# Attention prologues: gathers and combinations per token tile, value rows zeroed on ScalarE, roots ahead of further gathers, a bias on VectorE

## The edit

- All three attentions: gathers go out tile by tile (both k of one tile, then the next), with one semaphore per buffer and tile; `combine` starts a tile once its own rows have landed.
- Latent and sparse: only sequence 0 is gathered at the start. Sequence 1 follows GpSimd's root of sequence 0, sequences 2 and 3 follow the root of sequence 1, and then one sequence per root.
- Latent and decay: `vz` is zeroed by ScalarE (a copy with scale 0) in place of a GpSimd memset. Latent: `combine(0)` and `normalise(0)` move ahead of small vector work on biases.
- Sparse: `match` and `Qbd` are set after the last root in place of the first; the sample list waits only for an `iota` that now comes first.
- Decay: the bias `borow` is added to `h` by VectorE after each `normalise`, no longer by GpSimd.
- Routed expert stages: ScalarE loads its table for Exp ahead of the wait for the last stores.

```diff
@@ tiled_experts, ScalarE @@
                 store(N - 1)
+                a.preload_act_table(ACT.Exp)
                 for p in range(2):
                     a.wait_ge(stored[p], 16 * ((N + 1 - p) // 2))
-                a.preload_act_table(ACT.Exp)
@@ all three attentions: GpSimd's gather and VectorE's combine @@
-                    for k in range(K):
-                        for t in range(ST):
+                    for t in range(ST):
+                        for k in range(K):
...
-                            ).then_inc(came[b % 2], 16)
+                            ).then_inc(came[b % 2][t], 16)
...
-                    v.wait_ge(came[b % 2], 16 * K * ST * (b // 2 + 1))
-                    for k in range(K):
-                        for t in range(ST):
-                            j = b * ST + t
+                    for t in range(ST):
+                        j = b * ST + t
+                        v.wait_ge(came[b % 2][t], 16 * K * (b // 2 + 1))
+                        for k in range(K):
                             v.scalar_tensor_tensor(sh.h[:, j, :], gathered[b % 2][:, k * ST + t, :],
                                                    sh.weight[:, j + k * NT:j + k * NT + 1], sh.h[:, j, :], ALU.mult, ALU.add)
-                        v.drain()
-                    v.drain().then_inc(added, 1)
+                            last = v.drain()
+                    last.then_inc(added, 1)
@@ sparse_attention, GpSimd @@
+                g.iota(tok[:], ...).then_inc(tok_ready, 1)
                 gather(0)
-                g.iota(tok[:], ...)
...
-                gather(1)
                 for b in range(B):
                     rstd_of(g, sh, mv, rstd, var, rst, b + 1)
-                    if b + 2 < B:
-                        g.wait_ge(added, b + 1)
-                        gather(b + 2)
-                    if b == 0:
+                    for ahead in ((1,) if b == 0 else (2, 3) if b == 1 else (b + 2,)):
+                        if ahead < B:
+                            if ahead >= 2:
+                                g.wait_ge(added, ahead - 1)
+                            gather(ahead)
+                    if b == B - 1:
                         g.memset(match[:], 1.0)
                         g.memset(Qbd[:], 0.0)
@@ sparse_attention, VectorE @@
-                v.wait_ge(consts, 1)
+                v.wait_ge(tok_ready, 1)
                 v.tensor_copy(idx_f[:], idx_i[:])
@@ decay_attention, GpSimd @@
                 gather(0)
                 gather(1)
-                g.memset(vz[:], 0.0).then_inc(zeroed, 1)
                 for b in range(B):
                     rstd_of(g, sh, mv, rstd, var, rst, b + 1)
...
-                    g.wait_ge(bo_ready, 1)
-                    g.wait_ge(xn_ready, b + 1)
-                    g.tensor_tensor(sh.h[...], sh.h[...], bc(borow[:], [P, ST, D]), ALU.add).then_inc(biased, 1)
@@ decay_attention, ScalarE @@
+                a.activation(vz[:] as [P, 48, P], bc(sh.ones[:], ...), ACT.Copy, scale=0.0)
+                a.drain()
@@ decay_attention, VectorE @@
                     normalise(b)
+                    v.tensor_tensor(sh.h[...], sh.h[...], bc(borow[:], [P, ST, D]), ALU.add).then_inc(biased, 1)
                     if b >= 1:
                         odd_queries(b - 1)
@@ latent_attention, GpSimd (the loop over b as in sparse_attention) @@
                 gather(0)
-                gather(1)
                 g.memset(mask[:], 0.0)
-                g.memset(vz[:], 0.0)
                 g.drain()
@@ latent_attention, ScalarE @@
+                def clear_values(first, last):
+                    for b in range(first, last):
+                        a.activation(vz[:, b] as [P, 8, P], bc(sh.ones[:], ...), ACT.Copy, scale=0.0)
+
+                clear_values(0, 3)
                 for i, (n, w) in enumerate((("q", Wql), ("k", Wkl))):
+                    if i == 1:
+                        clear_values(3, 5)
                     for m in range(DC):
                         a.wait_ge(fold_ps, 2 * i + m + 1)
                         a.copy(w[:, m, :], p_fold[n][m][:]).then_inc(fold_ready, 1)
+                clear_values(5, B)
+                a.drain()
@@ latent_attention, VectorE @@
                 v.tensor_copy(bd_vo[:], p_vo).then_inc(vo_ready, 1)
+                combine(0)
                 v.wait_ge(small_ps, 1)
...
+                normalise(0)
                 v.wait_ge(bo_ps, 1)
                 v.tensor_tensor(borow[:], p_bo, bo[:], ALU.add).then_inc(bo_ready, 1)
-                combine(0)
-                normalise(0)
```

More of the change, by code:

```diff
@@ L1445, in sparse_attention @@
         p_c, p_out = pair(6), pair(7)
-        came = [sem(f"gathered{p}") for p in range(2)]
+        came = [[sem(f"gathered{p}_{t}") for t in range(ST)] for p in range(2)]
         (consts, pick_ready, added, var, rst, xn_ready, turned, xT_ready, xs_ps, xs_ready, q_ps, q_ready, ks_ps, kd_ready,
@@ L1457, in sparse_attention @@
                              "c_ps", "c_ready", "out_ps", "out_read"))
-        biased = sem("biased")
+        biased, tok_ready = sem("biased"), sem("tok_ready")
         with nc.Block() as block:
@@ L1469, in gather @@
                                 in_offset=bass.IndirectOffsetOnAxis(ap=sh.back[:, j:j + 1].bitcast(U32), axis=0)
-                            ).then_inc(came[b % 2], 16)
+                            ).then_inc(came[b % 2][t], 16)
+                g.iota(tok[:], [[P, ST]], base=0, channel_multiplier=1, allow_small_or_imprecise_dtypes=True).then_inc(tok_ready, 1)
                 gather(0)
-                g.iota(tok[:], [[P, ST]], base=0, channel_multiplier=1, allow_small_or_imprecise_dtypes=True)
                 g.iota(count[:], [[1, SAMPLES]], base=1, channel_multiplier=0, allow_small_or_imprecise_dtypes=True)
@@ L1774, in _ @@
                 for b in range(B):
+                    if b == 0:
+                        v.wait_ge(consts, 1)
                     if b + 1 < B:
@@ L1899, in decay_attention @@
         p_s, p_t, p_c, p_x = [pair(r) for r in range(R)], [bank[4], bank[5]], pair(6), pair(7)
-        came = [sem(f"gathered{p}") for p in range(2)]
-        (consts, bo_ps, bo_ready, biased, zeroed, added, var, rst, xn_ready, turned, xT_ready, q_ps, qe_ready, qo_ready, k_ps,
+        came = [[sem(f"gathered{p}_{t}") for t in range(ST)] for p in range(2)]
+        (consts, bo_ps, bo_ready, biased, added, var, rst, xn_ready, turned, xT_ready, q_ps, qe_ready, qo_ready, k_ps,
          k_ready, v_ps, v_ready) = (sem(n) for n in (
-             "consts", "bo_ps", "bo_ready", "biased", "zeroed", "added", "var", "rst", "xn_ready", "turned", "xT_ready", "q_ps",
+             "consts", "bo_ps", "bo_ready", "biased", "added", "var", "rst", "xn_ready", "turned", "xT_ready", "q_ps",
              "qe_ready", "qo_ready", "k_ps", "k_ready", "v_ps", "v_ready"))
@@ L1942, in _ @@
                         gather(b + 2)
-                    g.wait_ge(bo_ready, 1)
-                    g.wait_ge(xn_ready, b + 1)
-                    g.tensor_tensor(sh.h[:, b * ST:(b + 1) * ST, :], sh.h[:, b * ST:(b + 1) * ST, :],
-                                    bc(borow[:], [P, ST, D]), ALU.add).then_inc(biased, 1)
                 def negate(n):
@@ L2076, in _ @@
             def _(a):
+                a.activation(vz[:].rearrange("p b t n d -> p (b t n d)").rearrange("p (j q) -> p j q", q=P),
+                             bc(sh.ones[:], [P, B * ST * H // 2 * 3 * HD // P, P]), ACT.Copy, scale=0.0)
+                a.drain()
                 a.wait_ge(consts, 1)
@@ L2092, in _ @@
                     last.then_inc(k_ready, 1)
-                    if b == 0:
-                        a.wait_ge(zeroed, 1)
                     a.wait_ge(v_ps, b + 1)
@@ L2129, in _, with combine @@
             def _(v):
-                def combine(b, k):
-                    if k == 0:
-                        v.wait_ge(came[b % 2], 16 * K * ST * (b // 2 + 1))
+                def combine(b):
                     for t in range(ST):
                         i = b * ST + t
[L2135 to L2140, removed]
+                        v.wait_ge(came[b % 2][t], 16 * K * (b // 2 + 1))
+                        for k in range(K):
+                            v.scalar_tensor_tensor(sh.h[:, i, :], gathered[b % 2][:, k * ST + t, :],
+                                                   sh.weight[:, i + k * NT:i + k * NT + 1], sh.h[:, i, :], ALU.mult, ALU.add)
+                            last = v.drain()
+                    last.then_inc(added, 1)
                 def measure(b):
@@ L2172, in _ @@
                 for b in range(B):
-                    for k in range(K):
-                        combine(b, k)
+                    combine(b)
                     measure(b)
@@ L2179, in _ @@
                     normalise(b)
+                    v.tensor_tensor(sh.h[:, b * ST:(b + 1) * ST, :], sh.h[:, b * ST:(b + 1) * ST, :],
+                                    bc(borow[:], [P, ST, D]), ALU.add).then_inc(biased, 1)
```

(16 more changed lines are left out.)

## What the kernel has to compute

```python
h = h + sum_k weight[:, k] * results[back[:, k]]      # end of the expert stage before
xn = (h - mean(h)) / sqrt(var(h) + 1e-5)              # layer norm without gain
q, k, v = xn @ Wq + bq, xn @ Wk + bk, xn @ Wv + bv
h = h + attention(q, k, v) @ Wo + bo                  # latent, sparse or decay attention, 16 heads of 16
```

## Baseline

| what | value |
|---|---|
| time, median of 3 (lowest, highest) | 1929.08 us (1926.53, 1931.95) |
| the profiled execution: its time, its span | 1927.84 us, 1926.1 us |
| TensorE matmul busy | 1548.3 us (80%) |
| VectorE busy | 1154.4 us (60%) |
| ScalarE busy | 799.9 us (42%) |
| GpSimd busy | 380.0 us (20%) |
| mean granted TensorE clock | 0.925 |

### Its profile

How to read it: one execution, slowest core, us unless ns; L and a number is a source line. 1 busy time by engine, 2 the same in 40 slices (tenths; PEclk the granted TensorE clock), 3 DMA queues, 4 the chain that set the end, 5 groups by cost and what they waited for, 6 DMA issues and landing times. The chain is left out here.

```text
span 1926.1 us, 29321 instructions
## 1 busy us (share of the span) xinstructions
PE 1548.3 (80%) x9616; PEld 1229.1 (64%) x9616; DVE 1154.4 (60%) x3235; ACT 799.9 (42%) x2221; POOL 380.0 (20%) x494
## 2 busy tenths in 40 slices
PE   2889978998798778759597996699999587888365
PEld 1778756898687555449486794487787475555232
DVE  4787836454675777554265555333333377888596
ACT  0223322443111999437232442233323047999243
POOL 3100011431530000134542001310100371011000
PEclk9899989999899999869798998699999799999698
DMA  4000024232110000434110004232321320000001
GB/s 131 1 0 0 0 70 156 74 91 65 41 34 1 2 1 2 155 93 125 56 54 0 1 1 157 63 85 93 95 83 36 108 73 2 2 2 2 0 0 44
DMA packets 56295, 96.21 MB, mean 50 GB/s; under 512 B 15520, under 2 KB 40609, under 8 KB 53985
## 3 DMA queue, kind: packets, MB, share of 16 engines
q1 hardware_dynamic: 25184, 42.61, 6.6%
q0 software_dynamic: 11040, 30.16, 5.6%
q10 hardware_dynamic: 19936, 21.76, 3.2%
HBM read 70.65 MB, written 23.86 MB: 49 GB/s over the span
## 5 line engine op out<-in xcount | busy, mean ns | idle before, releaser
L2743 PE MATMUL x_bank<-x_xT,x_wf 128*128 128x320 f32 x512 | 141.5, 438 | 1.4 <-ACT x_xT L2765 1.4
L2754 PE MATMUL x_bank<-x_wp,x_hT 128*128 128x256 f32 x640 | 140.3, 380 | 1.1 <-DVE x_hT L2807 1.1
L2754 PEld LDWEIGHTS x_bank<-x_wp,x_hT 128*128 128x128 f32 x640 | 120.9, 190 | 19.1 <-DVE x_hT L2807 3.0
L2107 ACT ACTIVATE a_pr<-a_pr,a_negmax 128x256 f32<-128x256 f32 x256 | 127.1, 502 | 7.2 <-POOL a_negmax L1952 4.0
L2781 ACT ACTIVATE x_r<-x_bank 128x320 f32<-128x320 f32 x128 | 56.0, 438 | 174.9 <-PE x_bank L2743 174.9
L2743 PEld LDWEIGHTS x_bank<-x_xT,x_wf 128*128 128x128 f32 x512 | 98.5, 193 | 42.4 <-ACT x_xT L2765 1.8
L2807 DVE TENSOR_TENSOR x_hT<-x_r 128x320 f32<-128x320 f32 x128 | 63.0, 492 | 95.4 <-ACT x_r L2781 95.4
L2519 ACT ACTIVATE a_pr<-a_pr,a_negmax 128x128 f32<-128x128 f32 (+1 forms) x256 | 113.4, 449 | 5.5 <-DVEq L2612 2.3
L2190 DVE CUSTOM_DVE_ANT_0 a_pr<-a_bank,masks 128x256 f32<-128x256 f32 x256 | 93.2, 421 | 13.1 <-PE a_bank L2006 6.9
L100 POOL TENSOR_TENSOR a_rstd<-a_mv,minus_half 128x2 f32<-128x2 f32 x48 | 36.5, 761 | 292.9 <-DVE a_mv L355 207.9
L2019 PE MATMUL a_bank<-ident,a_pr 128*128 128x128 f32 x512 | 71.5, 283 | 22.5 <-ACT a_prT L2123 22.5
(11 more groups left out here) (621 smaller groups left out, 3937.4 us busy)
## 6 DMA issues: line engine op xcount, KB each, us to landing
slot_results<-x_y ACTq DMA_DIRECT2D x78, 128.0 KB, 1.9
x_wf<-L_ffn_c_fc SPq DMA_DIRECT2D x8, 1024.0 KB, 6.0
x_wp<-L_ffn_c_proj SPq DMA_DIRECT2D x8, 1024.0 KB, 4.8
x_weights<-L_ffn_experts SPq DMA_DIRECT2D x9, 768.0 KB, 8.9
slot_results<-x_y ACTq DMA_DIRECT2D x8, 640.0 KB, 5.0
x_weights<-L_ffn_experts SPq DMA_DIRECT2D x8, 513.0 KB, 11.4
normed_rows<-x0r_xn ACTq DMA_DIRECT2D x8, 256.0 KB, 3.3
normed_rows<-x1r_xn ACTq DMA_DIRECT2D x8, 256.0 KB, 6.8
```

Of the source, the lines that this page charges most:

```text
L2107: a.activation(pr[n % 2][:, r, t, :], pr[n % 2][:, r, t, :], ACT.Exp, bias=negmax[n % 2][:, r, t:t + 1], accum_out=rsum[b % 2][:, t, h:h + 1])
L2743: last = pe.matmul(p_g[n % GB], wf[p][:, c, f * P:(f + 1) * P], xT[p][:, c, half * HALF:(half + 1) * HALF], start=(c == 0), stop=(c == DC ...
L2754: last = pe.matmul(p_o[t % 2], hT[:, f, t * P:(t + 1) * P], wp[p][:, f, :], start=(f == 0), stop=(f == FC - 1))
```

## Measured

Change in run time: -1.4%.

The kernel after takes 1902.97 us, the median of 4 runs (1901.67 to 1903.29), against 1928.86 us before on the same chip (4 runs, 1926.53 to 1931.95). The ratio is 0.986 with a 95% interval of 0.985 to 0.988. The forecast was 1903 us.

What follows compares the result with a forecast made beforehand. TensorE in all three prologues was taken to wait for the first normalisation, held by GpSimd's late root. Latent 7.8, sparse 10.5, decay 5.4 and tables 2.6 sum to 26.3 us saved, giving 1903 us, range 1895 to 1914.

Steps and rivals of the forecast that it cites:

- Latent, forecast 7.8 us: Latent prologue: with four gathers and no memset ahead of the first normalisation, rows and TensorE start earlier, worth 7.8 us.
- starts near 487: Latent prologue: TensorE, which also waits for the bias row, starts near 487 us instead of 494.5.
- ScalarE's zeroing: Latent prologue: zeroing on ScalarE, estimated at about 8 us, fits before its results are needed.
- Sparse, forecast 10.5 us: Sparse prologue: earlier normalisation 0, sequence 1's root freed from the 5.23 us memset, no slow TensorE stretch; together 10.5 us.
- forecast 3.8: Sparse prologue: normalisation 0 comes about 3.8 us earlier through the early sample list and combining by tile.
- Decay, forecast 5.4 us: Decay prologue: without the 5.23 us memset directly ahead of the first root, everything starts 5.4 us earlier.
- TensorE's 6.7 us per sequence sets the pace: Decay prologue, after the earlier start: TensorE is the pacing engine at 6.7 us per sequence.
- VectorE's added bias fits: Decay prologue: the bias addition moved to VectorE, about 0.65 us per sequence, should fit within TensorE's pace.
- The reason given for the memset's price: Decay prologue: the 5.23 us GpSimd memset costs because it stood directly ahead of the first root; 5.4 us.
- Tables, forecast 2.6 us: Routed expert stages: two table loads of 1.28 us move under store waits, worth 2.6 us.
- Gathering by tile: Sparse prologue: combining by tile shortens the tail, part of normalisation 0 coming about 3.8 us earlier.

## Looking back

### Why the prediction was right, and where its steps missed

The main cause of the 25.9 us (1928.86 to 1902.97) is GpSimd's work list in the three attention prologues. Each prologue's start waits for a root that GpSimd takes (the variance of the layer norm to the power -1/2), and GpSimd had zeroing and further gathers ahead of it. With only GpSimd's old lists put back, its zeroing included, and all else of the change kept, the kernel took 1923.05 us: 20.1 of the 25.9 us were gone, and the latent, sparse and decay prologues grew by 7.0, 9.3 and 4.5 us. Because the engines downstream idle meanwhile, an earlier root moves everything behind it, and later waits took back little. In the latent and decay prologues it is the zeroing that held the first root (18.8 us behind the first gather with the old lists and 10.5 after; 15.6 and 10.7 us behind the decay stage's start). In the sparse one four gathers of sequence 1 held the first root (13.8 us behind GpSimd's first instruction, 9.8 after) and the setting of `match` and `Qbd` the second.

**Latent, forecast 7.8 us, measured 6.4.** The step that missed is that TensorE "starts near 487". It started 13.9 us behind the first gather, where the forecast put about 12.6. The combination moved ahead of the small work on biases, which therefore ended later; the bias row came at 488.7 although the normalised rows were there at 487.2, and TensorE waits for both. The combination by tile has a part in it too: with gathers and combinations of a whole sequence put back, TensorE started at 13.1 us. The move is right all the same: with the old order on VectorE put back the prologue took 3.3 us longer. ScalarE's zeroing fitted, as forecast: eight pieces of 1.05 us, 7.9 us of work.

**Sparse, forecast 10.5 us, measured 10.5.** The first normalisation starts 3.4 us earlier behind GpSimd's first instruction, 4.1 behind the first gather (forecast 3.8), and the second root no longer waits for the setting of `match` and `Qbd`. With those two alone put back behind the first root the prologue grew by 5.8 us: TensorE idled 5.41 us and its next sample products took 4.20 us instead of 2.45. Before the change they took 4.72 us at a granted clock of 0.50, the lower level of 1.2 GHz, after a wait of 3.0 us; after the change 2.45 us at 1.00, 2.4 GHz, with TensorE waiting no more than 0.5 us at a time from sequence 0's last transposes on. The rows of the two stretches, before and after (the column behind GpSimd's is the granted clock):

```profile
964.30:969.00 4.70, 4.70 (x11) 3.02 (x11) 2.55 (x8) 0.23 (x1) 3.55 (x5) 0.50 0.28 79
```

```profile
945.40:947.90 2.50, 2.50 (x11) 1.80 (x11) 0.97 (x2) 0.23 (x1) 1.90 (x2) 1.00 0.38 105
```

**Decay, forecast 5.4 us, measured 4.7.** Three steps missed here. First, TensorE started 4.9 us earlier (12.4 us behind the stage's start, before 17.3), not 5.4. Second, the forecast said that behind the start TensorE's 6.7 us per sequence sets the pace and VectorE's added bias fits. From the fourth sequence on VectorE set it, with its wait for each root: normalisations follow each other by 6.8 to 7.1 us and the transposes start as each ends, which cost 0.9 us from the second sequence to the last (41.0 us, before 40.1); the first sequence ran 0.6 us faster. The bias itself (0.69 us measured, 0.65 forecast) would have fitted. What the forecast put at nothing here is that a combination by tile takes some 0.35 us longer: with whole combinations put back, and the bias still on VectorE, normalisations followed each other by 6.5 us, TensorE set the pace at 6.7 us, and the prologue took 1.0 us less. Third, the forecast gave the whole term to the memset that stood ahead of the root. With the bias put back on GpSimd the prologue took 2.4 us longer, so half of the 4.7 us needs the moved addition: without it GpSimd's 7.2 us per sequence would have used up half of the earlier start. The move earns this only behind an earlier root: with GpSimd's old lists put back and the bias left on VectorE the prologue took 75.7 us, and 75.9 before the change.

The reason given for the memset's price was also only half of it. It delays the root behind it, and it holds VectorE's scalings as long as it runs. With the memset moved behind the first root, out of its way, the root came as early as after the change, but the normalisation took 5.63 us under a memset of 5.21 us, and the prologue was 76.0 us, as before the change. What pays is that ScalarE does the zeroing: in the latent prologue the first sequence's four combinations took 2.28 us beside it, and 2.18 us where GpSimd's old lists were put back and no zeroing ran. The Trainium skill, "SBUF — State Buffer", section "Who interferes with whom", has the rule: VectorE and GpSimd share a pair of ports, VectorE's copies and scalings can use it beside their own, whoever issues first holds it for the whole instruction and "the other **fully blocks** (not throttle)". The trace agrees, in the 5.63 us above and in the `match` and `Qbd` zeroing after the change, which stretches a 0.74 us normalisation to 2.99 us where TensorE has time to spare.

**Tables, forecast 2.6 us, measured 2.9** (1.1 and 1.8 us to GpSimd's first instruction): a load of 1.28 us now runs under the store wait. From first gather to first gather it is 1.1 us each; the other 0.7 us belong to the sparse prologue, whose first gather now follows the `iota`. No run put the loads alone back.

The terms add up to 24.5 us where the forecast had 26.3; the latent and decay ones were some 2 us too large together. The medians differ by 25.9 us, since whole times also scatter in stages that the change leaves alone, so the agreement with 1903 us to a tenth is partly luck. Gathering by tile, which the forecast counted for the sparse attention only, earns 2.4 us there and costs 0.4 and 1.0 us in the latent and decay ones.

### What to carry to other kernels

Look at what stands ahead of a short operation in its engine's own list, and who waits for it: here a 0.7 us root released the whole stage, and zeroing and gathers that nobody needed yet stood ahead of it. Zero large tiles on an idle engine that does not hold VectorE while it runs (ScalarE here); moving a GpSimd memset behind the critical operation is not enough if VectorE's scalings come next. Once the old wait is gone, ask again which engine sets the pace of the loop, because work that was hidden before (a bias row, an addition, extra drains) then costs. And try a move with and without the others: here the moved addition earned next to nothing without the earlier root.

### What the runs showed of the hardware that was not expected

With GpSimd's old lists put back its memset in the latent prologue, which only writes, and a tile that VectorE does not touch then, stretched VectorE's scaling of 128x2 elements from 0.17 to 7.00 us; with the decay bias put back on GpSimd its 1.28 us addition did the same on a smaller scale (1.18 us). The scaling's row starts 0.02 us ahead of the memset's, so it does not show which of the two was issued first. VectorE's combinations were not held: four of them took 1.83 us under the 6.94 us memset of the latent prologue before the change.

The weights of the last stage, loaded once the first sequence is combined, seem to slow gathers in flight: in the decay prologue after the change the last rows of sequence 1 were issued by 1514.07 and combined at 1519.96, 5.9 us later, with the loads started at 1511.90, where other gathers were combined 1.9 us after their issue. No run tested this, and it fell into slack.
